# One instruction over two neighbouring PSUM banks for U and W of two heads, in an attention and mixture-of-experts layer

## The chip, the cores and the metric

The kernel runs on one core of a Trainium2 chip. The metric is the device time of one execution, in microseconds (us). Three timed runs of the kernel before took 779.86, 780.18 and 781.47 us; the median is 780.18. An engine of the core is named as the profile names it: PE (TensorE, matmuls), PEld (its weight loads), DVE (VectorE), ACT (ScalarE), POOL (GpSimd), SP (SyncE, which here only issues DMAs).

## What is computed

One layer over x of shape (4, 1024, 128): a layer norm, then attention of 16 heads of 8 dimensions, then a mixture of 8 experts of which each token takes two, both added to x. What bears on the change is the attention. It has no softmax:

```python
s = jnp.einsum('bhtd,bhsd->bhts', q, k)
s = s - s.mean(axis=-1, keepdims=True)
mad = jnp.abs(s).mean(axis=-1, keepdims=True) + 1e-06
s = s / mad * score_gain
s = jnp.where(causal[None, None], s, -1000.0)
r = jnp.maximum(s, 0.0) ** POWER          # POWER = 4
att = r / (r.sum(axis=-1, keepdims=True) + 1e-06)
y = jnp.einsum('bhts,bhsd->bhtd', att, v)
```

So a score matters only where it is positive, to the fourth power, and the scale of a row is applied to its result at the end.

## The kernel before

The 64 pairs of batch and head are worked in 16 quads of four heads. A quad has 12 units (`STEPS`): a unit is one tile of 128 keys against one block of up to 512 queries. Tiles that the causal mask cuts are shortened: in a quad six units have 512 columns, two have 384, two 256 and two 128. The units of 256 and 128 columns are called narrow (`NARROW`); the other eight of a quad are wide. There are 192 units in all (`ALL`), of which 128 are wide.

For unit n the engines do the following, each in its own order, tied by semaphores.

- PE makes "pieces" (line 1072): scores of parts above the diagonal, needed only for the mean absolute score. DVE (line 1334) or ACT (line 840) sums the positive part of each. Which of the two takes a piece, and how many pieces a unit has, is written out by hand in `PLAN`.
- PE makes the scores of the unit's four heads (line 1081), in the order `HEADS[n]`, which is (0, 1, 2, 3) or (1, 0, 3, 2). In a wide unit each head takes a PSUM bank of 512 float32 for itself; in a narrow one two heads share a bank.
- ACT makes U = max(score, 0) from PSUM into SBUF (line 848 wide, one head each; line 851 narrow, two heads at once).
- DVE makes W = max(score, 0) * U, the square, from PSUM and U (line 1342 wide, one head each; line 1346 narrow, two heads at once). W ends the use of the score's bank, and `w_done` counts it.
- POOL clears what the mask cuts (`affine_select`, line 682). Two heads at a time W is squared in place, by POOL (line 693) or by ACT (line 869), as `by_pool` says.
- Two units later (`AVLAG`) PE multiplies W by V and U by a selecting vector (`average`, line 996, 16 matmuls of a unit), into the bank `acc`.
- Between its scores and its averages PE takes at most two steps of the experts (`FFN_AT`, lines 1011, 1027, 1031, 1036), which ACT and DVE evacuate; `WITHOUT` and `TWICE` say which units have no step or two.

PSUM has eight banks. Bank 7 is `acc`; the other seven (`NBANK`) are one ring. `takers` lists everything that takes a bank in the order in which PE comes to it (pieces, scores, steps of the experts), and the k-th taker gets bank k mod 7 (`PLACE`). Before PE writes a bank, `wait_bank` waits until the taker seven places ahead has been read for the last time. U and W have four buffers each (`NU`).

Every engine works strictly in the order of its program: a PE instruction that waits for a bank holds back every PE instruction behind it.

Of the kernel before, what the change touches and what calls it, by code (L numbers as in the profile page):

```python
# [5 lines left out]
F32 = mybir.dt.float32  # L6
BF16 = mybir.dt.bfloat16
I32 = mybir.dt.int32
ALU = mybir.AluOpType
ACT = mybir.ActivationFunctionType  # L10
AX = mybir.AxisListType.X

P = 128
# [5 lines left out]
HALF = 512  # L19
# [15 lines left out]
def layer_kernel(nc, x, w_attn, b_attn, w_proj, b_proj, score_gain, gate_w, gate_b, w_expert, out):  # L35
# [20 lines left out]
    NS = len(STEPS)  # L56
    LOW = [max(0, P * j - HALF * c) for c, j in STEPS]
    DIAG = [P * j >= HALF * c for c, j in STEPS]
    NARROW = [2 * (HALF - lo) <= HALF for lo in LOW]
# [7 lines left out]
    for g in range(4):  # L67
        short = []
        for n in range(TB - 1):
            k, w = P * (n + 1), T - P * (n + 1)  # L70
# [6 lines left out]
        while short:  # L77
            a = short.pop(0)
# [23 lines left out]
    HEADS = [(1, 0, 3, 2) if (PIECE_AT[n][-1][0] % 2 == 0) else (0, 1, 2, 3) for n in range(ALL)]  # L102
# [6 lines left out]
    NU, AVLAG = 4, 2  # L109
# [35 lines left out]
    NBANK = 7  # L145
# [7 lines left out]
    PLACE = {who: k for k, who in enumerate(takers)}  # L153
# [15 lines left out]
    ctx = ExitStack()  # L169
    with ctx:  # L170
# [88 lines left out]

        xt = [xt_all[:, 2 * i:2 * i + 2, :] for i in range(NXT)]  # L260

        bank = [ctx.enter_context(nc.psum_tensor(f"bank{i}", [P, 2, HALF], F32)) for i in range(4)]


        c_pool, c_vec, c_tile = sem("constants_pool"), sem("constants_vec"), sem("tile_constants")
# [68 lines left out]
        U = [tmp(f"U{i}", [P, 4, HALF]) for i in range(NU)]  # L334
# [17 lines left out]
        x_v = x.rearrange("b (t p) c -> p (b t) c", p=P)  # L352
        out_v = out.rearrange("b (t p) c -> p (b t) c", p=P)
        y_v = ys_d[0:TOPK * N].rearrange("(k t p) c -> p k t c", k=TOPK, p=P)
        flat = [bk[:, :, :].rearrange("p a n -> p (a n)") for bk in bank]
        row = lambda v: v.rearrange("(a n) -> a n", a=1)
        s_q = s_d.rearrange("k (q g) t -> q k g t", g=4)

# [13 lines left out]
        def score(n, k):  # L372

            w = HALF - LOW[n % NS]
            if not NARROW[n % NS]:
                return bank_of("score", 4 * n + k)[:, 0:w]
            return bank_of("score", 4 * n + k % 2)[:, k // 2 * (HALF // 2):k // 2 * (HALF // 2) + w]

        def score_pair(n, r):

            return bank_of("score", 4 * n + r).rearrange("p (g t) -> p g t", g=2)[:, :, 0:HALF - LOW[n % NS]]

        piece = lambda m: bank_of("piece", m)
        acc = bank[3][:, 1, :]
# [323 lines left out]
        def _(act):  # L708
# [113 lines left out]
            for n in range(ALL + AVLAG + 2):  # L822
# [10 lines left out]
                if n < ALL:  # L833
                    for m, e in PIECE_AT[n]:
                        if e == "A":
                            act.wait_ge(p_ready, m + 1)
                            k_th, at = PIECE_COUNT[m]["A"], 0
                            wait(act, p_used["A"], k_th - 1)
                            for g, _, _, w, col in PIECES[m % NP]:
                                last = act.activation(junk["A"][k_th % 2][:, at:at + w], piece(m)[:, at:at + w], ACT.Relu,  # L840
                                                      accum_out=msum[:, m // NP, g, col:col + 1])
                                at += w
                            last.then_inc(p_used["A"], 1)
                    w = HALF - LOW[n % NS]
                    wait(act, used, n - NU + 1)
                    for k, g in enumerate(HEADS[n]) if not NARROW[n % NS] else ():
                        act.wait_ge(s_ready, 4 * n + k + 1)
                        act.activation(U[n % NU][:, g, 0:w], score(n, k), ACT.Relu).then_inc(u_ready, 1)  # L848
                    for k, g in enumerate(HEADS[n][0:2]) if NARROW[n % NS] else ():
                        act.wait_ge(s_ready, 4 * n + k + 3)  # L850
                        act.activation(U[n % NU][:, g::2, 0:w], score_pair(n, k), ACT.Relu).then_inc(u_ready, 2)  # L851
                    for kind, i in FFN_AT[n]:
                        evacuate(kind, i)
                    for b in side(n, S_SQUARE):
                        act.wait_ge(fin_v, NSC * b + 1)
                        act.activation(fw[:, 2, :], fw[:, 1, :], ACT.Square, scale=gsign[:, 4:5]).then_inc(fin_v, 1)
                        act.wait_ge(fin_v, NSC * b + 2)
                        act.activation(fw[:, 1, :], fw[:, 2, :], ACT.Square, scale=SMALL ** 0.5).then_inc(fin_v, 1)
# [20 lines left out]
        def _(pe):  # L879
# [177 lines left out]
            for n in range(ALL + AVLAG):  # L1057
                q, par = n // NS, n // NS % 2
                if n < ALL:
# [16 lines left out]
                                    last.then_inc(p_ready, 1)  # L1076
                    (c, j), lo = STEPS[n % NS], LOW[n % NS]
                    for k, g in enumerate(HEADS[n]):
                        if k < 2 or not NARROW[n % NS]:
                            wait_bank(pe, "score", 4 * n + k)  # L1080
                        pe.matmul(score(n, k), KS[par][in_rows[g % 2], g // 2, P * j:P * (j + 1)],  # L1081
                                  QS[par][in_rows[g % 2], g // 2, HALF * c + lo:HALF * (c + 1)], start=True, stop=True).then_inc(s_ready, 1)
# [56 lines left out]
        def _(vec):  # L1139
# [187 lines left out]
            for n in range(ALL):  # L1327
# [9 lines left out]
                        last.then_inc(p_used["V"], 1)  # L1337
                w = HALF - LOW[n % NS]
                wait(vec, used, n - NU + 1)
                for k, g in enumerate(HEADS[n]) if not NARROW[n % NS] else ():  # L1340
                    vec.wait_ge(u_ready, 4 * n + k + 1)
                    vec.scalar_tensor_tensor(W[n % NU][:, g, 0:w], score(n, k), 0.0,  # L1342
                                             U[n % NU][:, g, 0:w], ALU.max, ALU.mult).then_inc(w_done, 1)
                for k, g in enumerate(HEADS[n][0:2]) if NARROW[n % NS] else ():
                    vec.wait_ge(u_ready, 4 * n + 2 * k + 2)
                    vec.scalar_tensor_tensor(W[n % NU][:, g::2, 0:w], score_pair(n, k), 0.0,  # L1346
# [72 lines left out]
```

## Time and profile before

| | |
|---|---|
| median of three timed runs | 780.18 us |
| profiled execution, first to last instruction (its span) | 788.9 us |
| PE busy | 728.0 us (92%) |
| DVE busy | 674.6 us (86%) |
| ACT busy | 632.4 us (80%) |
| POOL busy | 586.0 us (74%) |
| U of wide units, line 848 | 512 instructions, 251.5 us |
| W of wide units, line 1342 | 512 instructions, 300.7 us |

The page gives no time of the profiled execution other than its span, which is 8.7 us above the median of the timed runs. Busy times of different engines overlap, so they don't add to the span. Matmuls are pipelined and their ends are modelled: PE being busy does not mean that PE does all it could. The units run from about 62 us to about 766 us of the span; ahead of that lie the layer norm, the projections and the routing, behind it the last scaling and the output.

### The profile page before, as it was taken

The page shows a single profiled execution, that of the slowest core. Times are in us where ns is not written, and L with a number is a line of the kernel's source. Part 1 is how long each engine was busy: PE and PEld are TensorE (multiplying, and loading weights), DVE is VectorE, ACT ScalarE, POOL GpSimd, SP SyncE. Part 2 cuts the span into 40 slices and gives each one's busy share as a digit, 9 for nine tenths or more (in the row PEclk, how much of TensorE's full clock was granted, in tenths as well). Part 3 has the DMA queues.
Part 4 walks back from the last instruction along what each step waited for, and adds up shares of the span by engine and source line. Part 5 has one row for each costly group of instructions (what it writes and reads, how often), then busy time and mean ns, then how long its engine had stood idle before and what let it go on. Part 6 is the DMA issues. An engine that isn't in the chain of part 4 may idle for free.

```text
span 788.9 us, 17943 instructions
## 1 busy us (share of the span) xinstructions
PE 728.0 (92%) x5853; PEld 339.1 (43%) x5853; DVE 674.6 (86%) x1962; ACT 632.4 (80%) x1374; POOL 586.0 (74%) x594
## 2 busy tenths in 40 slices
PE   7878797788999999999999999999999999998995
PEld 6632121223445454444545435453535555452225
DVE  7669898889889889898888898889988888889982
ACT  3777988879888878888888878888888887788870
POOL 4015778676998979697878888787978879698770
PEclk9997989789999999999999999999999999999798
DMA  9876122166244534232533434152234523320388
GB/s 262 282 209 220 38 70 67 33 163 178 37 120 148 146 91 101 77 111 72 152 102 112 118 111 124 26 155 99 47 116 136 154 86 99 106 66 22 76 107 169
DMA packets 58350, 90.86 MB, mean 115 GB/s; under 512 B 8961, under 2 KB 41345, under 8 KB 58257
## 3 DMA queue, kind: packets, MB, share of 16 engines
q1 hardware_dynamic: 43200, 75.21, 33.8%
q0 software_dynamic: 10784, 12.53, 7.0%
q10 hardware_dynamic: 4272, 1.98, 0.9%
q8 instruction: 47, 0.77, 0.4%
q14 instruction: 47, 0.38, 0.2%
HBM read 61.29 MB, written 28.06 MB: 113 GB/s over the span
## 4 chain that ended last, share of the span: by engine, by line
PE 53%; ACT 14%; POOL 13%; DVE 11%; issue 6%; DMA 2%; another core or an unknown queue 0%; DVEq 0%; SPq 0%; ACTq 0%; POOLq 0%
PE bank L996 21%; ACT U L848 7%; POOL W L693 7%; PE bank L1031 6%; DVE W L1342 6%; PE bank L1072 5%; PE bank L1011 5%; PE bank L1081 5%; PE bank L1036 4%; ACT W L869 3%; POOL W L682 2%; DVE junk_V L1334 2%; POOL weighted_y L657 2%; PE bank L920 2%; POOL sorted_x L632 2%
## 5 line engine op out<-in xcount | busy, mean ns | idle before, releaser
L1342 DVE SCALAR_TENSOR_TENSOR W<-bank,U 128x512 f32<-128x512 f32 (+1 forms) x512 | 300.7, 649 | 24.2 <-ACT U L848 18.7
L693 POOL TENSOR_TENSOR W<-W 128x1024 f32<-128x1024 f32 (+3 forms) x216 | 304.0, 1420 | 21.6 <-DVE W L1342 10.4
L996 PE MATMUL bank<-W,VS 128*10 128x512 f32 (+3 forms) x1536 | 299.7, 512 | 19.4 <-ACT W L869 8.0
L996 PE MATMUL bank<-U,usel 128*10 128x512 f32 (+3 forms) x1536 | 296.2, 510 | 0.0
L848 ACT ACTIVATE U<-bank 128x512 f32<-128x512 f32 (+1 forms) x512 | 251.5, 591 | 32.3 <-PE bank L1081 24.7
L1334 DVE TENSOR_SCALAR_CACHE_REDUCE junk_V<-bank 128x128 bf16<-128x128 f32 (+3 forms) x493 | 220.7, 493 | 50.4 <-PE bank L1072 40.6
L869 ACT ACTIVATE W<-W 128x1024 f32<-128x1024 f32 (+3 forms) x168 | 148.1, 904 | 8.5 <-POOL W L682 7.3
L682 POOL TENSOR_SCALAR_AFFINE_SELECT W<-W 128x512 f32<-128x512 f32 x127 | 81.5, 641 | 83.9 <-DVE W L1342 49.2
L1081 PE MATMUL bank<-QS,KS 48*128 48x512 bf16 (+3 forms) x768 | 133.7, 333 | 9.8 <-DVE W L1342 6.8
L840 ACT ACTIVATE junk_A<-bank 128x512 bf16<-128x512 f32 (+2 forms) x147 | 82.1, 563 | 55.6 <-PE bank L1072 46.6
L1072 PE MATMUL bank<-KS,QS 48*128 48x512 bf16 (+3 forms) x640 | 95.1, 327 | 6.3 <-DVE junk_V L1334 3.7
L996 PEld LDWEIGHTS bank<-U,usel 128*10 128x10 f32 x1536 | 60.1, 92 | 89.1 <-issue 82.0
L996 PEld LDWEIGHTS bank<-W,VS 128*10 128x10 f32 x1536 | 64.9, 101 | 72.4 <-issue 37.7
L1072 PEld LDWEIGHTS bank<-KS,QS 48*128 48x128 bf16 x640 | 29.1, 95 | 143.6 <-issue 109.9
L657 POOL DMA_INDIRECT weighted_y<-yb,row_to x78 | 77.6, 995 | 15.0 <-issue 12.5
L1011 PE MATMUL bank<-xT,wb 128*128 128x256 f32 x312 | 77.2, 391 | 2.8 <-DVE zT L1297 2.3
L1031 PE MATMUL bank<-zT,wb 128*128 128x256 f32 x312 | 77.6, 392 | 2.2 <-DVE zT L1297 1.6
L1081 PEld LDWEIGHTS bank<-QS,KS 48*128 48x128 bf16 x768 | 51.6, 95 | 53.9 <-DVE W L1342 30.6
L632 POOL DMA_INDIRECT sorted_x<-xn_row,pos x64 | 62.4, 976 | 16.2 <-issue 14.7
L1346 DVE SCALAR_TENSOR_TENSOR W<-bank,U 128x256 f32<-128x256 f32 (+1 forms) x128 | 65.2, 550 | 3.2 <-ACT U L851 2.2
L1031 PEld LDWEIGHTS bank<-zT,wb 128*128 128x128 f32 x312 | 56.2, 190 | 21.0 <-issue 10.6
L1011 PEld LDWEIGHTS bank<-xT,wb 128*128 128x128 f32 x312 | 56.3, 190 | 20.5 <-issue 13.2
(166 smaller groups left out, 666.5 us busy)
## 6 DMA issues: line engine op xcount, KB each, us to landing
wb<-in_experts SPq DMA_DIRECT2D x39, 707.0 KB
qk_parts<-parts SPq DMA_DIRECT2D x8, 768.0 KB, 6.0
KS<-qk_parts SPq DMA_DIRECT2D x192, 32.0 KB
QS<-qk_parts SPq DMA_DIRECT2D x192, 32.0 KB
xt_all<-sorted_x SPq DMA_DIRECT2D x39, 130.0 KB
sorted_x<-xt_all SPq DMA_DIRECT2D x3, 1300.0 KB, 12.1
xn_row<-weighted_y POOLq DMA_DIRECT2D x6, 512.0 KB, 6.5
v_stationary<-vb SPq DMA_DIRECT2D x4, 640.0 KB, 5.0
```

Of the source, the lines that this page charges most:

```text
L657: pool.indirect_dma_start(ys_d, bass.IndirectOffsetOnAxis(row_to[k][:, m:m + 1], 0), yb[k][:, m, :], None).then_inc(fy[k], 16)
L682: pool.affine_select(out=slot[:, :, 0:P], in_=slot[:, :, 0:P], compare_op=ALU.is_ge, fill=0.0, base=0, pattern=[[0, 4], [1, P]], channel_m ...
L693: pool.tensor_tensor(some, some, some, ALU.mult).then_inc(r_ready[n % NU], 1)
L848: act.activation(U[n % NU][:, g, 0:w], score(n, k), ACT.Relu).then_inc(u_ready, 1)
L869: act.activation(some, some, ACT.Square).then_inc(r_ready[y % NU], 1)
L996: last = pe.matmul(acc[32 * g:32 * g + VW, lo:HALF], usel[:, :] if of_u else VS[q % 2][:, j, :, g], (U if of_u else W)[n % NU][:, g, 0:HAL ...
L1011: last = pe.matmul(bank_of(part, k)[:, h * R:(h + 1) * R], w[:, at + h * P:at + (h + 1) * P], moving, start=True, stop=True)
L1031: last = pe.matmul(to[:, at:at + R], w[:, in_w:in_w + P], zT[k % 2][:, i % 2, h, :], start=(h == 0), stop=(h == 1))
L1072: last = pe.matmul(piece(m)[:, at[j]:at[j] + w], QS[par][in_rows[g % 2], g // 2, P * t:P * (t + 1)], KS[par][in_rows[g % 2], g // 2, k:k + ...
L1081: pe.matmul(score(n, k), KS[par][in_rows[g % 2], g // 2, P * j:P * (j + 1)], QS[par][in_rows[g % 2], g // 2, HALF * c + lo:HALF * (c + 1)] ...
L1334: last = vec.tensor_scalar(junk["V"][k_th % 2][:, at:at + w], piece(m)[:, at:at + w], 0.0, None, ALU.max, ALU.add, accum_out=msum[:, m // ...
L1342: vec.scalar_tensor_tensor(W[n % NU][:, g, 0:w], score(n, k), 0.0, U[n % NU][:, g, 0:w], ALU.max, ALU.mult).then_inc(w_done, 1)
```

## The change

The PSUM tensor is declared once over all eight banks, so that an access may run over two banks. A new helper `scores_at` gives for a wide unit its two pairs of heads (0, 1) and (2, 3): where the banks of a pair are neighbours, one access over both; where the first lies in bank 6 and the second in bank 0, two accesses as before. ACT and DVE make U and W with one instruction per access. ACT waits for the scores of both heads of a pair, also where the pair is split. DVE waits for the U of what it reads. The semaphores are raised by the number of heads, so all counts stay. In wide units PE still makes the scores in the order `HEADS[n]`, but puts head g in place g of the unit, where before it took the places in the order of `HEADS[n]`. Narrow units are as they were.

```diff
-        bank = [ctx.enter_context(nc.psum_tensor(f"bank{i}", [P, 2, HALF], F32)) for i in range(4)]
+        banks = ctx.enter_context(nc.psum_tensor("banks", [P, NBANK + 1, HALF], F32))
+        bank = [banks[:, 2 * i:2 * i + 2, :] for i in range(4)]
...
+        def scores_at(n):
+
+            out = []
+            for first in (0, 2):
+                at, w = PLACE["score", 4 * n + first] % NBANK, HALF - LOW[n % NS]
+                if at + 1 < NBANK:
+                    out.append((slice(first, first + 2), 2, banks[:, at:at + 2, 0:w]))
+                else:
+                    out += [(slice(k, k + 1), 1, banks[:, at_k:at_k + 1, 0:w]) for k, at_k in ((first, at), (first + 1, 0))]
+            return out
...
-                    for k, g in enumerate(HEADS[n]) if not NARROW[n % NS] else ():
-                        act.wait_ge(s_ready, 4 * n + k + 1)
-                        act.activation(U[n % NU][:, g, 0:w], score(n, k), ACT.Relu).then_inc(u_ready, 1)
+                    for heads, count, some in scores_at(n) if not NARROW[n % NS] else ():
+                        act.wait_ge(s_ready, 4 * n + (heads.stop + 1) // 2 * 2)
+                        act.activation(U[n % NU][:, heads, 0:w], some, ACT.Relu).then_inc(u_ready, count)
...
                     for k, g in enumerate(HEADS[n]):
+                        if not NARROW[n % NS]:
+                            k = g
                         if k < 2 or not NARROW[n % NS]:
                             wait_bank(pe, "score", 4 * n + k)
...
-                for k, g in enumerate(HEADS[n]) if not NARROW[n % NS] else ():
-                    vec.wait_ge(u_ready, 4 * n + k + 1)
-                    vec.scalar_tensor_tensor(W[n % NU][:, g, 0:w], score(n, k), 0.0,
-                                             U[n % NU][:, g, 0:w], ALU.max, ALU.mult).then_inc(w_done, 1)
+                for heads, count, some in scores_at(n) if not NARROW[n % NS] else ():
+                    vec.wait_ge(u_ready, 4 * n + heads.stop)
+                    vec.scalar_tensor_tensor(W[n % NU][:, heads, 0:w], some, 0.0,
+                                             U[n % NU][:, heads, 0:w], ALU.max, ALU.mult).then_inc(w_done, count)
```

## Rows read from the trace of the kernel before

**Rows 1.** Part 1 of the page: busy time, share of the span, instructions.
```profile
PE 728.0 (92%) x5853; PEld 339.1 (43%) x5853; DVE 674.6 (86%) x1962; ACT 632.4 (80%) x1374; POOL 586.0 (74%) x594
```
**Rows 2.** Stretches of the span: length, then busy us of each engine (instructions), granted clock.
```profile
core 0: us, PE busy (x) PEld busy (x) DVE busy (x) ACT busy (x) POOL busy (x), PEclk, DMA share, GB/s
62.00:250.00 188.00, 164.65 (x1305) 56.86 (x1305) 165.75 (x483) 163.10 (x338) 143.65 (x143) 0.89 0.35 102
250.00:710.00 460.00, 449.02 (x3788) 224.89 (x3790) 408.73 (x1136) 382.82 (x875) 380.83 (x379) 1.00 0.38 106
710.00:766.00 56.00, 50.73 (x431) 13.80 (x427) 51.09 (x142) 47.89 (x106) 46.02 (x42) 0.88 0.44 72
```
**Rows 3.** Chain that ended last, by line: 62 to 250, 250 to 710, 710 to 766 us.
```profile
by line: PE bank L996 22.4%; ACT U L848 11.5%; issue 9.2%; DVE W L1342 7.6%; ACT W L869 7.2%; POOL sorted_x L632 6.7%; POOL W L693 6.3%; PE bank L1072 5.9%; PE bank L1081 4.3%; POOL W L682 3.4%; DVE junk_V L1334 3.3%; PE bank L1011 2.0%; DM
...
by line: PE bank L996 25.3%; PE bank L1031 10.0%; POOL W L693 7.9%; PE bank L1011 7.7%; PE bank L1072 6.5%; ACT U L848 6.0%; PE bank L1081 5.7%; PE bank L1036 5.6%; issue 5.0%; DVE W L1342 4.8%; POOL weighted_y L657 2.6%; POOL W L682 1.9%; 
...
by line: DVE W L1342 20.2%; PE bank L996 16.5%; ACT U L848 10.6%; issue 10.0%; POOL W L693 7.9%; DVE junk_V L1334 7.3%; ACT W L869 6.1%; PE bank L1081 5.0%; POOL W L682 3.5%; PE bank L1072 3.3%; DVE W L1346 3.1%; ACT junk_A L840 2.8%; POOL 
```
**Rows 4.** Timeline, 265 to 270 us: start, us, engine, line, count [idle before <-releaser].
```profile
265.72 2.06 ACT L848 ACTIVATE U<-bank 128x512 f32<-128x512 f32 x4 [0.93 <-PE bank L1081]
...
266.42 2.48 DVE L1342 SCALAR_TENSOR_TENSOR W<-bank,U 128x512 f32<-128x512 f32 x4
...
268.60 0.69 PE L1081 MATMUL bank<-QS,KS 48*128 48x384 bf16 x4
...
268.96 0.09 PEld L1081 LDWEIGHTS bank<-QS,KS 48*128 48x128 bf16 x1 [0.26 <-issue]
...
269.23 1.99 PE L1011 MATMUL bank<-xT,wb 128*128 128x256 f32 x8
```
**Rows 5.** Groups by line and shape, whole span: busy us, mean ns | idle before.
```profile
L1342 DVE SCALAR_TENSOR_TENSOR W<-bank,U 128x512 f32<-128x512 f32 x384 | 238.3, 682 | 16.7 <-ACT U L848 12.3 <-issue 2.1
L848 ACT ACTIVATE U<-bank 128x512 f32<-128x512 f32 x384 | 198.9, 619 | 28.9 <-PE bank L1081 24.7 <-PE bank L996 3.6 <-issue 0.5
L848 ACT ACTIVATE U<-bank 128x384 f32<-128x384 f32 x128 | 52.7, 506 | 3.4 <-remote 3.2
L1346 DVE SCALAR_TENSOR_TENSOR W<-bank,U 128x512 f32<-128x512 f32 x64 | 41.0, 683 | 0.9 <-ACT U L851 0.9
L1346 DVE SCALAR_TENSOR_TENSOR W<-bank,U 128x256 f32<-128x256 f32 x64 | 24.2, 418 | 2.3 <-ACT U L851 1.3 <-issue 0.2 <-PE bank L996 0.2
```
**Rows 6.** Lines 724 (ACT) and 1278 (DVE), over two banks: ns min/median/max.
```profile
L724 ACT ACTIVATE xnT_all<-bank x4: 1012/1020/1023, 14.0 to 31.4; 128x1024 f32<-128x1024 f32 x4
...
L1278 DVE TENSOR_SCALAR parts<-bank,gsign,bq_s x2: 1344/1344/1344, 57.5 to 59.5; 128x1024 bf16<-128x1024 f32 x2
```
**Rows 7.** Waits, 62 to 250 us: who waited for whom, us in total, times, longest.
```profile
PEld bank L1081 <- DVE W L1342: 15.1, 33, 0.8
...
PEld bank L1072 <- DVE W L1342: 13.4, 15, 1.7
...
PE bank L1081 <- DVE W L1342: 3.8, 16, 0.6
```
**Rows 8.** Waits, 250 to 710 us, the same columns.
```profile
DVE W L1342 <- ACT U L848: 14.9, 40, 0.9
...
PEld bank L1081 <- DVE W L1342: 10.6, 27, 0.5
...
PEld bank L1072 <- DVE W L1342: 5.5, 8, 0.9
...
PE bank L1081 <- DVE W L1342: 2.0, 10, 0.2
```
**Rows 9.** Line 1342 between 710 and 766 us: who waited for it (us, times).
```profile
  PEld bank L1072: 6.0, 6
  PEld bank L1081: 5.0, 13
...
  PE bank L1081: 1.0, 4
```

More of the change, by code:

```diff
@@ L354, in layer_kernel @@
         y_v = ys_d[0:TOPK * N].rearrange("(k t p) c -> p k t c", k=TOPK, p=P)
-        flat = [bk[:, :, :].rearrange("p a n -> p (a n)") for bk in bank]
+        flat = [bk.rearrange("p a n -> p (a n)") for bk in bank]
         row = lambda v: v.rearrange("(a n) -> a n", a=1)
```

## The prediction

> **What bounds the kernel now.** I read the shares of busy time first [rows 1]: PE 92%, DVE 86%, ACT 80%. An average over stages can't say which engine a change has to relieve, so the stretches come next [rows 2]. Between 250 and 710 us PE is busy 449.02 of 460 us (98%), DVE 408.73 (89%), ACT 382.82 (83%): a middle in which PE has 11 us of idle time in all. Ahead of it (62 to 250) PE is busy 164.65 of 188 (88%), and DVE 165.75, as much; behind it (710 to 766) PE and DVE stand at 91% each. The chain that ended last says the same [rows 3]: in the middle the PE lines 996, 1031, 1011, 1072, 1081 and 1036 are 60.8% of it, U 6.0% and W 4.8%; in the first stretch PE's four lines are 34.6%, U 11.5%, W 7.6%; in the last W alone is 20.2%, U 10.6%, PE 24.8%. So PE is what ends last over most of the run. The change gives PE nothing to do less; it touches ACT and DVE, which PE waits for in places.
>
> Then I looked at one unit to see how PE waits for them [rows 4]. The four U start at 265.72, the four W at 266.42, 0.70 later, about a first U (0.62, [rows 5]) and a handover of 0.08. The W run without a gap until 266.42 + 2.48 = 268.90. PE has begun the next unit's scores at 268.60 but holds its last weight load back until 268.96, 0.06 after the last W, and the step of the experts follows at 269.23. That last W is what PE was waiting for, and what set it was U's latency, not DVE's load.
>
> **The change, part by part.** *How many.* There are 128 wide units with two pairs each, 256 pairs. Going through the order of `takers` modulo seven, the first head of 43 pairs falls on bank 6, so these stay two instructions. 213 pairs become one instruction on each engine: 213 fewer on ACT and on DVE, 85 units wholly paired and 43 with one pair.
>
> *Engine time saved.* ACT: four U take 2.06 [rows 4], one 0.62 [rows 5], so start to start is (2.06 - 0.62)/3 = 0.48. One over two banks isn't in the trace for this line. From 384 to 512 columns U goes from 506 to 619 ns, 0.88 ns a column, which gives 0.62 + 512 x 0.88 = 1.07 for 1,024; line 724, a copy over two banks by ACT, took 1.02 [rows 6]. I take 1.03, nearer to the measured one. It then occupies ACT for 1.03 less the overlap 0.14 = 0.89 to 0.90, against 0.96: 0.06 saved a pair. DVE: four W 2.48, one 0.68, so 0.60 each; the narrow form goes from 418 to 683 ns for 256 columns more, 1.035 ns a column [rows 5], so a pair lasts 0.68 + 0.53 = 1.21, or 1.34 if it is as slow as line 1278 over two banks [rows 6]. I take 1.21, since line 1346 is the same operation; it occupies DVE for 1.13 against 1.20, 0.07 saved. In all 213 x 0.06 = 13 us of ACT and 213 x 0.07 = 15 us of DVE.
>
> *What becomes later.* In a unit like that of [rows 4], with U's start as zero: before, the W of heads 0 to 3 end at 1.38, 1.98, 2.58 and 3.18. After, U of the first pair ends at 1.03, its W starts at 1.11 and ends at 2.32; the second starts at 1.11 + 1.13 = 2.24 (its U is done at 0.90 + 1.03 = 1.93) and ends at 3.45. So the banks of heads 0 to 3 come free 0.94, 0.34, 0.87 and 0.27 later. I take 0.28 for the last of a unit and 0.34 for the first pair. At 1.34 for a pair of W the last would be 0.53 later; where DVE comes to W more than 0.42 after the first U (so that U's pair is there anyway), the last W ends 0.14 earlier. The wait of ACT for a second score and the other order of places cost nothing I can see: PE makes two scores of a pair side by side.
>
> The Trainium skill has a rule on either side of this, in "Perfetto Trace Analysis", section "Optimizing Scalar/DVE Operations": grouping operations helps throughput if the engine is saturated, but where ScalarE or VectorE are not saturated and cause bubbles on other engines, breaking instructions up lets work complete sooner. It gives some 125 ns of overhead to a DVE instruction on PSUM, by which DVE would save an estimated 213 x 0.125 = 27 us. By the first half the sum would be a gain, by the second a loss.
>
> *What that costs PE.* Middle: 27 weight loads of scores waited for W there and 8 of pieces [rows 8]. At 27 x 0.28 + 8 x 0.34 = 10.3 us if each is lost whole. The chain is PE's for 61% by the lines that the row shows, and smaller PE lines are cut off; I take 0.7, 7.2 us. From below: PE itself had run dry in only 10 of those waits [rows 8], the others being weight loads held while earlier matmuls still ran; 10 x 0.28 = 2.8. From above: each of the some 82 wide units of the middle pays 0.28, 23 us. Outer stretches: 33 + 13 loads of scores and 15 + 6 of pieces [rows 7, 9], 46 x 0.28 + 21 x 0.34 = 20.0; PE is about a third of the chain there: 6.7, between nothing and 20.
>
> *What ACT and DVE give back on the chain.* U saves 0.06 of 0.96 (6%), W 0.07 of 1.20 (6%), in 213 of 256 pairs: 5% of their time on the chain. In the middle 10.8% of 460 = 50 us, in the first stretch 19.1% of 188 = 36, in the last 30.8% of 56 = 17 [rows 3]; 103 us x 0.05 = 5 us. This holds only where blocks of U or W stand whole on the chain, so nothing to 5; I take 5, because the shifts above are not all on it.
>
> *Other engines.* POOL's mask and the squares of a pair come 0.28 to 0.34 later too. Averages use them two units later, and PE, itself held up by then, finds them as ready as before: nothing, and if that cover is gone, part of the high end below. ACT is done with its U 0.1 earlier, which brings the experts' evacuations forward, but PE hardly waits for these.
>
> *Sum.* 7.2 + 6.7 - 5 = +9 us. Against the profiled execution: 788.9 + 9 = 798 us of span; that execution is 8.7 us above the median of the timed runs, a difference that I keep, so 780.2 + 9 = 789 us.
>
> **The rivals.** *DVE is the bound, and the change is faster.* If scores come early enough that U waits behind pieces or DVE behind its own queue, every pair shortens the cycle by 0.07. For it: DVE is at 88 to 91% in the outer stretches, and W is the largest line of the chain in the last one [rows 2, 3]. Against it: in the middle DVE idled 40 times for U, 14.9 us [rows 8], and that wait grows from 0.6 to 1.03 a unit. It decides where more than about half of the wide units have W starting over 0.42 behind the first U. Half of the 15 us is then gained: 773; all of it would be 765. The grouping half of the Trainium skill's rule, in the section named above, is this rival.
>
> *Absorbed.* The loads wait, but PE is still working off matmuls, so only the dry waits count: 10 in the middle, 16 ahead of it and 4 behind [rows 7, 8, 9], 30 x 0.28 = 8.4, of which the outer ones again by a third: 2.8 + 1.9 = 4.7, against the 5 given back. 780. For it: PE's idle time at line 1081 is a fifth of that of its loads (2.0 against 10.6). Against it: where the load is late the matmul behind it and all that follows are late as well, as at 268.96 and 269.23 [rows 4].
>
> *Worse.* The shift is lost in all waits of all three stretches, 10.3 + 20.0 = 30, or the W pair costs as much as line 1278: 810. For it: in the outer stretches DVE is nearly full, and idle time put ahead of a W can't be made up. Against it: U and W do get shorter.
>
> *It does not do what it says.* Only 43 of 256 pairs are split, so this has no weight of its own.
>
> **How the numbers follow.** Likeliest, slower through later banks: 0.52, 789 us, its own range 783 to 800. Absorbed: 0.12, 780. Faster: 0.22, around 773. Worse: 0.14, above 800. About 0.2% (1.6 us, the spread of the three runs) is what a measurement can tell: faster 0.22, same 0.12, slower 0.66. The range that leaves out 2 in 10 takes in the faster case down to its middle and a part of the worse one: 773 to 804.
>
> **What would show it.** In the profile after: lines 848 and 1342 with 213 fewer instructions each; pairs of 1.03 and 1.21 us (1.34 would raise the sum); the start of W about 1.1 us behind U's, not 0.7; more and longer waits of the loads of lines 1081 and 1072 for W; PE's busy share in the middle under 98%; DVE's idle time ahead of W well above the 14.9 us of the middle. I am wrong if PE's waits for W don't grow though W starts later, or if the middle stretch isn't longer; and wrong on the mechanism if the middle is unchanged and the time went to the outer stretches.

## The result, and the profile after

The changed kernel took 799.09 us (median of four runs, 796.01 to 799.95) against 780.25: 1.0233 times as long, 95% interval 1.0211 to 1.0255. A second series gave 797.24 and 1.0206 (1.0171 to 1.0241). So it is slower by 16 to 19 us, where 9 were forecast: the direction was right and the size half of what it is.

One thing about the ground on which the forecast stood comes first. The execution whose trace was read before had a span of 788.9 us. A second trace of the same kernel has 779.9. The first one lost most of its 9 us at the beginning, between 62 and 250 us: PE did 1305 matmuls there [rows 2], the second trace 1369. The middle is the same in both. The busy time of the engines in the first two stretches, of the kernel before, second trace, answers to [rows 2] (columns as there):

```profile
core 0: us, PE busy (x) PEld busy (x) DVE busy (x) ACT busy (x) POOL busy (x), PEclk, DMA share, GB/s
62.00:250.00 188.00, 169.71 (x1369) 60.94 (x1367) 172.38 (x503) 169.56 (x353) 150.99 (x151) 0.89 0.38 112
250.00:710.00 460.00, 450.06 (x3794) 223.23 (x3792) 409.22 (x1132) 382.92 (x871) 380.76 (x376) 1.00 0.38 103
```

All that follows compares with this second trace where a span matters. As stretches don't hold the same work in two kernels, the next table goes by units: from the start of the first score matmul of unit 0 to that of unit 48, of 48 to 174, and of 174 to 191, in us, from the starts of the score matmuls in each trace.

| kernel | units 0 to 48 | 48 to 174 | 174 to 191 | span |
|---|---|---|---|---|
| before, first trace | 173.1 | 472.4 | 55.8 | 788.9 |
| before, second trace | 165.3 | 471.8 | 55.5 | 779.9 |
| changed, first trace | 168.1 | 484.6 | 56.9 | 794.3 |
| changed, second trace | 168.0 | 484.8 | 56.8 | 796.1 |

The middle, in which PE had almost no idle time, is where 13 of the 16 us of span went; 2.7 went at the beginning, 1.3 at the end, and ahead of unit 0 the changed kernel was 0.8 shorter. A fraction of one or two us in the last stretch says little: kernels whose code is the same there came out between 53 and 56.

The page's first part of the changed kernel, to be set against [rows 1]:

```profile
PE 718.2 (90%) x5853; PEld 331.8 (42%) x5853; DVE 661.7 (83%) x1749; ACT 623.2 (78%) x1161; POOL 586.5 (74%) x594
```

DVE and ACT have 213 instructions less each and are busy 13 and 9 us less, as the change meant. Now the middle, units 48 to 174, as one stretch: first the kernel before (second trace), then the changed one.

```profile
227.00:699.00 472.00, 462.15 (x3917) 232.78 (x3913) 419.47 (x1168) 393.10 (x902) 391.32 (x392) 1.00 0.39 107
```
```profile
227.20:711.80 484.60, 463.33 (x3918) 230.37 (x3916) 412.20 (x1035) 388.00 (x767) 391.40 (x391) 1.00 0.38 104
```

PE does the same matmuls in both (3917 and 3918), at full granted clock, and is busy as long. What grew is its idle time: from 9.9 to 21.3 us. DVE and ACT do their work in 7 and 5 us less, and the stretch is 12.6 longer all the same. What PE waited for in these two stretches (us in total, times, longest), the kernel before first:

```profile
PE bank L996 <- POOL W L693: 3.0, 7, 0.9
...
PE bank L1081 <- DVE W L1342: 1.6, 8, 0.2
...
PE bank L1011 <- DVE W L1342: 0.3, 2, 0.2
```
```profile
PE banks L1095 <- DVE W L1356: 10.0, 27, 0.9
PE banks L1008 <- POOL W L705: 2.6, 7, 0.6
...
PE banks L1048 <- DVE W L1356: 2.1, 3, 1.0
...
PE banks L1023 <- DVE W L1356: 1.2, 3, 0.8
```

PE's idle time for W went from 1.9 to 13.3 us. That is 11.4 more, and all its idle time grew by 11.4; its waits for POOL's squares did not grow.

The groups of the two merged lines in the changed kernel, by shape (busy us, mean ns of one | idle before), answer to [rows 5]:

```profile
L1356 DVE SCALAR_TENSOR_TENSOR W<-banks,U 128x1024 f32<-128x1024 f32 x159 | 188.8, 1219 | 40.0 <-ACT U L860 37.1 <-PE banks L1008 0.4
L860 ACT ACTIVATE U<-banks 128x1024 f32<-128x1024 f32 x159 | 156.9, 1029 | 32.0 <-PE banks L1095 31.0
L1356 DVE SCALAR_TENSOR_TENSOR W<-banks,U 128x768 f32<-128x768 f32 x54 | 49.7, 952 | 9.3 <-ACT U L860 9.0
```

A pair of 1,024 columns takes 1.03 us on ACT and 1.22 on DVE: an access over two banks costs what its columns cost. DVE stood idle 37.1 us for the U of such pairs, where the whole shape of 512 columns had 12.3 [rows 5].

Who waited for whom between 250 and 710 us, in the changed kernel (us in total, times, longest), answers to [rows 8]:

```profile
DVE W L1356 <- ACT U L860: 36.6, 57, 1.5
...
PEld banks L1095 <- DVE W L1356: 22.8, 41, 1.2
...
PE banks L1095 <- DVE W L1356: 9.4, 25, 0.9
PE banks L1048 <- DVE W L1356: 2.1, 3, 1.0
...
PE banks L1023 <- DVE W L1356: 1.2, 3, 0.8
```

The chain of waiting can be read from top to bottom: DVE waits for U 36.6 us, not 14.9; the score's weight loads wait for W 41 times and 22.8 us, not 27 times and 10.6; and PE itself has run dry for W (no matmul left to work off) at line 1095 in 9.4 us, not 2.0. One row goes the other way: the loads of pieces, which had waited 8 times and 5.5 us for W [rows 8], wait twice and 0.6 us (`PEld banks L1084`).

The same unit as in [rows 4], in the timeline of the changed kernel:

```profile
259.21 1.94 ACT L860 ACTIVATE U<-banks 128x1024 f32<-128x1024 f32 x2 [1.05 <-PE banks L1095]
...
260.37 2.35 DVE L1356 SCALAR_TENSOR_TENSOR W<-banks,U 128x1024 f32<-128x1024 f32 x2 [0.75 <-ACT U L860]
...
261.66 0.39 PE L1084 MATMUL banks<-KS,QS 48*128 48x512 bf16 x3
...
261.89 0.33 PE L1095 MATMUL banks<-QS,KS 48*128 48x384 bf16 x2
...
262.78 0.34 PE L1095 MATMUL banks<-QS,KS 48*128 48x384 bf16 x2 [0.56 <-DVE W L1356]
```

The first W starts 1.16 us behind the first U (before: 0.70), and the last ends 3.51 behind it (before: 3.18). Before, PE got the last two banks one after the other and was held at the last alone; here it has two scores at 261.89 and then stands until the second pair of W is done at 262.72, as the other two want the banks of that pair.

### The profile page after: what moved, and what is told of

The parts are those of the page before. It is cut to its first block, busy times and chain, and to the rows that moved or that the text cites. A ratio compares the mean times of both kernels' runs of the same rounds, so it can differ in the third digit from the quotient of the medians.

```text
span 794.3 us, 17736 instructions
## 1 busy us (share of the span) xinstructions
PE 718.2 (90%) x5853; PEld 331.8 (42%) x5853; DVE 661.7 (83%) x1749; ACT 623.2 (78%) x1161; POOL 586.5 (74%) x594
## 4 chain that ended last, share of the span: by engine, by line
PE 49%; DVE 17%; ACT 13%; POOL 10%; issue 8%; DMA 1%; DVEq 0%; ACTq 0%; SPq 0%; POOLq 0%
PE banks L1008 20%; DVE W L1356 12%; ACT U L860 7%; POOL W L705 6%; PE banks L1023 5%; PE banks L1043 5%; PE banks L1095 5%; PE banks L1084 5%; PE banks L1048 4%; ACT W L881 2%; POOL W L694 2%; DVE junk_V L1348 1%; POOL weighted_y L669 1%; ACT junk_A L852 1%; PE banks L932 1%
## 5 line engine op out<-in xcount | busy, mean ns | idle before, releaser
L1356 DVE SCALAR_TENSOR_TENSOR W<-banks,U 128x1024 f32<-128x1024 f32 (+3 forms) x299 | 288.7, 1008 | 53.8 <-ACT U L860 50.5
L1008 PE MATMUL banks<-W,VS 128*10 128x512 f32 (+3 forms) x1536 | 298.3, 510 | 10.5 <-ACT W L881 5.1
L1008 PE MATMUL banks<-U,usel 128*10 128x512 f32 (+3 forms) x1536 | 294.8, 508 | 0.0
L860 ACT ACTIVATE U<-banks 128x1024 f32<-128x1024 f32 (+3 forms) x299 | 238.7, 861 | 38.0 <-PE banks L1095 36.8
L1348 DVE TENSOR_SCALAR_CACHE_REDUCE junk_V<-banks 128x128 bf16<-128x128 f32 (+3 forms) x493 | 220.3, 492 | 42.9 <-PE banks L1084 41.1
L1095 PE MATMUL banks<-QS,KS 48*128 48x512 bf16 (+3 forms) x768 | 126.3, 334 | 34.0 <-DVE W L1356 32.6
L852 ACT ACTIVATE junk_A<-banks 128x512 bf16<-128x512 f32 (+2 forms) x147 | 81.9, 560 | 59.7 <-PE banks L1084 59.4
L1084 PE MATMUL banks<-KS,QS 48*128 48x512 bf16 (+3 forms) x640 | 93.7, 325 | 2.9 <-DVE parts L1292 1.6
L669 POOL DMA_INDIRECT weighted_y<-yb,row_to x78 | 77.6, 995 | 14.9 <-issue 12.1
L1084 PEld LDWEIGHTS banks<-KS,QS 48*128 48x128 bf16 x640 | 28.9, 94 | 138.1 <-issue 115.0
L1023 PE MATMUL banks<-xT,wb 128*128 128x256 f32 x312 | 77.1, 390 | 4.5 <-DVE zT L1311 2.1
L1043 PE MATMUL banks<-zT,wb 128*128 128x256 f32 x312 | 77.5, 391 | 2.4 <-DVE zT L1311 2.1
L644 POOL DMA_INDIRECT sorted_x<-xn_row,pos x64 | 62.5, 976 | 16.3 <-issue 15.4
L1023 PEld LDWEIGHTS banks<-xT,wb 128*128 128x128 f32 x312 | 56.1, 189 | 22.3 <-issue 14.9
## 6 DMA issues: line engine op xcount, KB each, us to landing
sorted_x<-xt_all SPq DMA_DIRECT2D x3, 1300.0 KB, 11.9
```

The costliest lines, as they stand in the source:

```text
L860: act.activation(U[n % NU][:, heads, 0:w], some, ACT.Relu).then_inc(u_ready, count)
L1008: last = pe.matmul(acc[32 * g:32 * g + VW, lo:HALF], usel[:, :] if of_u else VS[q % 2][:, j, :, g], (U if of_u else W)[n % NU][:, g, 0:HAL ...
L1023: last = pe.matmul(bank_of(part, k)[:, h * R:(h + 1) * R], w[:, at + h * P:at + (h + 1) * P], moving, start=True, stop=True)
L1043: last = pe.matmul(to[:, at:at + R], w[:, in_w:in_w + P], zT[k % 2][:, i % 2, h, :], start=(h == 0), stop=(h == 1))
L1084: last = pe.matmul(piece(m)[:, at[j]:at[j] + w], QS[par][in_rows[g % 2], g // 2, P * t:P * (t + 1)], KS[par][in_rows[g % 2], g // 2, k:k + ...
L1348: last = vec.tensor_scalar(junk["V"][k_th % 2][:, at:at + w], piece(m)[:, at:at + w], 0.0, None, ALU.max, ALU.add, accum_out=msum[:, m // ...
```

## The experiments

The theory (A): U and W of two heads in one instruction end together and later, so PE gets banks later, and as PE takes everything in order, it loses that time. The rivals: (B) an access over two PSUM banks costs more than two over one; (C) the loss is in the order of places and in ACT's wait for two scores; and, once (A) stood, whether every merged pair costs its share or only those for which PE is waiting. All are compared with the kernel before in the same series.

**The kernel before, again**, without an edit.

> The kernel before, once more, for a second trace of it. The first trace has a span of 788.9 us, though the timed runs took 780 us: either the profiled execution was an unlucky one (then this span is near 779 us and the stretch from 62 to 250 us is shorter by some 8 to 10 us, since the units after number 48 ran at 2.6% less time each than in the kernel after), or profiling stretches this kernel (then the span is near 789 us again).

Measured: 780.39 us, ratio 0.9993 (0.9975 to 1.0010), span 779.9. The first trace was the unlucky one.

**Places and waits only.**
```diff
-                if at + 1 < NBANK:
+                if False:
...
-                    out += [(slice(k, k + 1), 1, banks[:, at_k:at_k + 1, 0:w]) for k, at_k in ((first, at), (first + 1, 0))]
+                    out += [(slice(k, k + 1), 1, banks[:, at_k:at_k + 1, 0:w]) for k, at_k in ((first, at), (first + 1, (at + 1) % NBANK))]
```

> The changed kernel with every pair of heads split into two instructions: the new order of places and ACT's wait for both scores of a pair stay, nothing is merged. Theory A (banks come free later because U and W of two heads end together): about 780 us, within 2 us of before. Rival C (the loss is in the order of places and in ACT's wait for the second score): most of the 19 us, 793 to 799 us.

Measured: 782.12 us, ratio 1.0024 (1.0009 to 1.0038). Rival C explains some 2 us of the 19, by the interval at most 3. The prediction had cost this at nothing.

**U alone merged, and W alone merged.**
```diff
-        def scores_at(n):
+        def scores_at(n, by):
...
-                if at + 1 < NBANK:
+                if at + 1 < NBANK and by == "A":     # the other kernel: by == "V"
```

> Only U is made for two heads by one instruction; W stays one head each. By the measured durations all four W start and end about 0.41 us later (U of a pair 1.03 against 0.61), and ACT is relieved by 11 us. Theory A: the last bank of a unit comes free later than in the changed kernel (0.41 against 0.3 us), that of heads 0 and 2 much earlier (0.41 against 0.9): if the last bank decides, as much as the change or more, 797 to 805 us; if the banks of heads 0 and 2 decide, about half, 785 to 792 us. Rival B (a PSUM access over two banks by DVE is what costs): 780 us or less.

> Only W is made for two heads by one instruction; U stays one head each. The first W then starts 0.48 us later (two U of 0.48 apart), banks of heads 0 to 3 come free about 1.0, 0.4, 0.9 and 0.35 us later, DVE is relieved by 13 us. Theory A: as much as the whole change, 795 to 803 us, whichever bank decides. Rival (what costs is ACT's long U, in which its other work waits): near 782 us.

Measured: U alone 794.16 us, ratio 1.0194 (1.0153 to 1.0235); W alone 803.56, ratio 1.0305 (1.0274 to 1.0336). Each half of the change loses. W alone loses more than both together, which fits its later start: there the first W starts 1.22 us behind the first U, in the changed kernel 1.16 (medians of the middle's units of 512 columns), and ACT isn't relieved. In the kernel with U alone every W reads one bank, and it loses 13.6 us: rival B is out for DVE, and the 1.03 us of a pair of U had excluded it for ACT.

**A wait alone.** Nothing merged, but the first W of a pair waits for both U:
```diff
-                    vec.wait_ge(u_ready, 4 * n + k + 1)
+                    vec.wait_ge(u_ready, 4 * n + k // 2 * 2 + 2)
```

> The kernel before with nothing merged; only DVE's first W of each pair of heads in wide units waits until U of both heads is there. That puts the first W 0.48 us later (the distance of two U) where DVE had been waiting for U, and all four banks of such a unit 0.48 us later; no engine time is saved. Theory A (late banks): by the 13.6 us that a shift of 0.42 us cost in the kernel with U alone merged, 0.48/0.42 x 13.6 = 16, 793 to 800 us. Rival B (it is the access over two PSUM banks that costs): 780 us.

Measured: 796.75 us, ratio 1.0204 (1.0176 to 1.0233). This is the change's loss without the change: the same instructions as before, only later. The loads wait about as long in total between 250 and 710 us as in the changed kernel, in more and shorter waits; PE's own idle time grows less:

```profile
DVE W L1342 <- ACT U L848: 36.9, 62, 1.5
PEld bank L1081 <- DVE W L1342: 22.3, 54, 0.5
PE bank L1081 <- DVE W L1342: 5.5, 24, 0.3
```

Its units 48 to 174 take 485.8 us, 14.0 more than before. PE's idle time for W makes 6.0 of these, and another 6.0 are busy time of PE with the same matmuls (462.0 before, 468.0 here). As the ends of matmuls are modelled, that split is not firm.

**A release alone.** Nothing merged and no W later, but PE takes the bank of a head only when W of both heads of the pair is done:
```diff
-                return w_done, n + 1 + (n % 4 + 1) * NARROW[n // 4 % NS]
+                return w_done, (n // 2 * 2 + 2) if not NARROW[n // 4 % NS] else n + 1 + n % 4 + 1
```

> The kernel before with nothing merged and no W later; only PE's wait for a score's bank in wide units is for the W of both heads of the pair, so the banks of heads 0 and 2 count as free 0.60 us later, those of heads 1 and 3 as before. If the late last bank is all that costs: 780 to 782 us. If the banks of heads 0 and 2 cost too, by the difference between W alone merged (23 us, heads 0 and 2 0.9 to 1.0 later, the last 0.39) and U alone merged (13.6 us, all 0.42): 785 to 790 us.

Measured: 786.23 us, ratio 1.0079 (1.0048 to 1.0110). The banks of heads 0 and 2 cost too, about a third of the loss; in its trace 2.5 us of it lie in units 48 to 174, where the change lost 12.8. Between 250 and 710 us the loads waited 31 times and 15.2 us, PE itself 5.3:

```profile
PEld bank L1081 <- DVE W L1342: 15.2, 31, 1.1
PE bank L1081 <- DVE W L1342: 5.3, 11, 0.8
```

**Three lists of 24 units.** U and W merged in the listed wide units only, all others as before:
```diff
+        PAIRED = [...]
...
+                    for heads, count, some in scores_at(n) if n in PAIRED else ():
...
+                    for k, g in enumerate(HEADS[n]) if not NARROW[n % NS] and n not in PAIRED else ():
```

> U and W merged only in 24 wide units (38 pairs) in which, in the trace of the kernel before, the first W starts over 0.4 us after the first U is done, because DVE is still at earlier work; all other units as before. Theory A: U of the pair is there in time, the last W ends 0.14 us earlier, nothing is lost: 778 to 781 us. Rival (each merged pair costs its share of the 19 us, wherever it stands): 780.6 + 38 x 19/213 = 784 us.

> U and W merged only in 24 other wide units (38 pairs too), units between 48 and 144 in which the first W follows the first U within 0.13 us and the next unit's scores start within 0.08 us of the W that frees their bank. Theory A: each loses between the shift of the last W (0.33 us) and 0.53 us (seen after unit 56): 24 x 0.33 to 0.53 = 8 to 13 us, 788 to 794 us. Rival (each merged pair costs its share, wherever it stands): 784 us, as in the list of late units.

> U and W merged only in 24 further wide units (42 pairs), in which the first W follows the first U within 0.13 us as in the units of the list that lost, but whose banks were wanted again only 0.2 to 3.5 us after they came free in the trace of the kernel before, so that by that trace the delays of 0.33 to 0.94 us reach PE in almost none of them (0.3 us in all). Narrow form of theory A (only units lose whose bank PE is already waiting for): 780 to 782 us. Wide form (the W that comes later also holds back DVE's next work, and what hangs on that, so every unit loses in which DVE waits for U): as the 38 pairs of the other list, 42 x 4.7/38 = 5.2 us, 785 to 786 us.

Measured: the units in which DVE comes late 780.07 us, ratio 0.9995 (0.9981 to 1.0010); the units for whose banks PE was waiting 785.19, ratio 1.0058 (1.0041 to 1.0075); the units with slack 780.93, ratio 0.9989 (0.9972 to 1.0006). About the same number of merged pairs (38, 38, 42), and only one of the three costs anything. So it is not the merging that costs, and not lateness as such either (in the list with slack W starts as late), but lateness where PE wants the bank at once or, as the last two runs below show, before the delay is over. My price of 8 to 13 us for the losing list was too high: it lost 4.7, 0.20 us a unit, less than the 0.33 by which the last W is late. In its trace the dry waits of PE between 250 and 710 us show it, those of the list with slack don't. The losing list first, the list with slack second (line 1361 is the merged W, 1365 the single one):

```profile
PEld banks L1100 <- DVE W L1361: 14.7, 23, 1.2
PE banks L1100 <- DVE W L1361: 7.0, 18, 0.9
```
```profile
PEld banks L1100 <- DVE W L1365: 9.7, 25, 0.5
...
PE banks L1100 <- DVE W L1365: 2.1, 10, 0.2
PEld banks L1100 <- DVE W L1361: 1.4, 6, 0.5
```

**One pair of the two.**
```diff
-                if at + 1 < NBANK:
+                if at + 1 < NBANK and first:          # the other kernel: and not first
```

> U and W merged for the second pair of heads only (108 pairs), the first pair stays one head each. The first W starts as early as before; the last W ends 0.11 us later, the bank of head 2 comes free 0.7 us later. From the runs so far all banks later cost about 33 us for each us (13.6 for 0.42, 16.2 for 0.48) and the banks of heads 0 and 2 alone 10 (5.8 for 0.60): 3.6 for the last, 2.9 for head 2, so about 6.5 us, 784 to 789 us. Rival (each merged pair costs its share): 19 x 108/213 = 9.6 us, 790 us.

> The converse: U and W merged for the first pair of heads only (105 pairs). The first W starts 0.41 us later, heads 1, 2 and 3 come free 0.34 us later, head 0 0.94 us later. By the same prices 0.34 x 33 = 11 and 2.9 for head 0: about 14 us, 791 to 798 us. Rival (each merged pair costs its share): 9.4 us, 790 us, as with the second pair alone.

Measured: second pair alone 792.94 us, ratio 1.0150 (1.0116 to 1.0184); first pair alone 792.65, ratio 1.0154 (1.0123 to 1.0185). They came out equal, so my prices, which told them apart, failed on the whole. By stretch they hold roughly in the middle (6.5 and 14 forecast) and fail outside it: the second pair alone costs 4.4 us in the first 48 units, 6.1 in the middle, 2.2 behind; the first pair alone 2.0, 10.7 and nothing. What makes the second pair so dear in the outer stretches I didn't find out.

**The changed kernel, again.**

> The changed kernel once more, for a second trace on the same chip as the others: the first trace, of 794.3 us, was the shortest of four runs. Expected 797 to 800 us, with the stretch from unit 48 to unit 174 some 13 us longer than in the second trace of the kernel before, as in the first trace of the changed one.

Measured: 797.24 us, span 796.1, the middle 484.8 us.

**U ahead of ACT's piece.** The converse: nothing merged, and U earlier than in the kernel before, in the wide units in which ACT has a piece to sum. `act_pieces()` is the loop over ACT's pieces, as it was:
```diff
+                    later = not NARROW[n % NS]          # third kernel: n in a list of 40 units
+                    if not later:
+                        act_pieces()
...
                         act.activation(U[n % NU][:, g, 0:w], score(n, k), ACT.Relu).then_inc(u_ready, 1)
+                        if later and k == 1:            # second kernel: k == 3
+                            act_pieces()
```

> The kernel before with nothing merged, but in the 55 wide units in which ACT sums a piece, it makes U of the first two heads ahead of that piece (0.6 us, and 0.2 us for its sum) and not behind it. U then starts up to 0.6 us earlier and the first W 0.3 to 0.4 us, until DVE's own piece holds it; the piece's bank comes free 0.8 to 1.0 us later. Theory A in the other direction (the time from the scores to the last W bounds those units in the kernel before too): the units of the losing list paid 0.20 us each (4.7 us in 24) for a W 0.33 us later, and 30 of such units have a piece on ACT: 30 x 0.35 x 0.6 = 6 us back, 773 to 777 us. Rival (the kernel before sits at PE's own bound and only a loss shows): 780 us. Rival (the piece's bank is what PE waits for next): 783 us or more.

> As the run before it, but with U of all four heads ahead of ACT's piece; the piece's bank comes free 1.5 to 2 us later, U of heads 2 and 3 don't wait for the piece. Theory A: U no longer limits W, so as much as with two heads ahead, 773 to 777 us, unless the piece's bank is then missing; in that case it falls behind the run with two, 778 to 785 us.

> As the first, but only in the 30 of the 55 units whose next scores start within 0.08 us of the W that frees their bank. Theory A: nearly all of the gain of the first run, 774 to 777 us, since the other units have slack; rival (the gain, if there is one, comes from elsewhere): half or less of it.

Measured: two U ahead in all 55 units 781.77 us, ratio 1.0021 (1.0008 to 1.0033); four ahead 790.08, ratio 1.0121 (1.0101 to 1.0141); two ahead in the 30 units that PE waits for (of the 40 listed, 30 have a piece on ACT) 778.71, ratio 0.9984 (0.9968 to 0.9999). The 6 us did not come, and with all 55 units a loss of 1.6, where the rival of the piece's bank expected 3 or more. What PE waited for in units 48 to 174 shows why: with two U ahead its idle time for W falls from 1.9 to 0.7 us, and 3.2 us for ACT's piece come in its place, with four ahead 12.7 at the same line (226.27 to 699.76 and 230.41 to 709.55 us):

```profile
PE bank L1019 <- ACT junk_A L843: 3.2, 9, 0.5
```
```profile
PE bank L1019 <- ACT junk_A L843: 12.7, 11, 1.5
```

There were only 1.9 us of such idle time to win. In the middle of the kernel with 30 units U of 24 such units starts 0.36 us sooner after the scores and the first W 0.32, but the last W only 0.06 (means over these units, from the two traces), because U of heads 2 and 3 now stand behind the piece; and units 48 to 174 take 471.6 us, against 471.8. That agrees with (A), in which the last W counts, but doesn't prove that an earlier last W would give time back: no kernel here made the last W earlier without making a piece's bank later. With four U ahead, where that bank comes free later still, the kernel loses 10 us. The 1.6 us by which the third kernel is shorter are at the edge of what these runs tell, and lie outside the middle; it is the only one here whose interval is below the kernel before.

**The rest of the middle.** The three lists account for 7.0 us of the middle's 12.8 (5.1, 1.4 and 0.5 between units 48 and 174). The 25 wide units of the middle in none of them, alone, and together with the losing list; the edit is that of the lists.

> U and W merged only in the 25 wide units between 48 and 174 that are in none of the three lists (39 pairs): in 21 of them PE came to one of the banks 0.1 to 0.85 us after it was free in the kernel before, in four at once. Of the 12.8 us that the middle of the changed kernel lost the three lists account for 7.0 (5.1, 1.4, 0.5). Theory A (a unit loses what its banks' lateness exceeds their slack by, and these losses add): the other 5.8, so 784 to 788 us. Rival (the losses of the lists don't add; merging in units that follow each other uses up slack that one unit alone has): 780 to 783 us here.

> U and W merged in the 24 units of the losing list and in these 25, in none else (77 pairs). If the losses add and the middle's loss is in these units: 4.7 + 5.8 = 10.5, 789 to 793 us, with the stretch of units 48 to 174 at 481 to 484 us. If slack is used up only where all wide units are merged: 785 to 788 us.

Measured: the 25 units 786.45 us, ratio 1.0078 (1.0053 to 1.0103); both lists 792.19, ratio 1.0150 (1.0125 to 1.0176). Units 48 to 174 take:

| merged units | number | 48 to 174, us | more than before |
|---|---|---|---|
| none | 0 | 471.8 | |
| losing list | 24 | 476.9 | 5.1 |
| the 25 others | 25 | 478.4 | 6.6 |
| both | 49 | 483.7 | 11.9 |
| list with slack | 24 | 473.2 | 1.4 |
| late units | 11 of the 24 | 472.3 | 0.5 |
| all | 84 | 484.6 | 12.8 |

The losses add (5.1 + 6.6 = 11.7), and 49 of the 84 wide units hold nearly all that the middle lost. Of the 25 units only four are among those for whose banks PE was waiting before; in the others it came to the bank on which it was closest 0.1 to 0.85 us after it was free. In 14 of these 21 the second pair of heads is one instruction, and PE wanted the bank of head 2 only 0.2 to 0.92 us after its W; a merged pair frees that bank 0.93 later (3.51 instead of 2.58 behind the first U). Between 250 and 710 us the waits of the kernel with both lists are nearly those of the changed kernel:

```profile
PEld banks L1100 <- DVE W L1361: 22.1, 39, 1.2
PE banks L1100 <- DVE W L1361: 8.3, 24, 0.9
PE banks L1053 <- DVE W L1361: 2.0, 3, 0.8
```

## Why the prediction was right or wrong

- *How many, and what an instruction costs.* Right: 213 fewer on each engine; a pair of U 1.03 us (1.03 forecast), a pair of W 1.22 (1.21).
- *Engine time saved.* 13 us of DVE busy time, as the page shows (15 forecast), 9 of ACT (13 forecast). The middle grew all the same.
- *What becomes later.* Right in kind and nearly in size: the last W 0.33 later in the unit shown (0.28 forecast), of which 0.05 is the longer handover from U to W, 0.13 us and not 0.08 to 0.10.
- *ACT's wait for a second score, and the order of places, cost nothing.* Wrong by some 2 us (1.0024).
- *What it costs PE in the middle.* Wrong, and this is the step that failed: 7.2 us, less its part of the 5 given back, 4.7 in all, where 12.8 were lost. The mechanism was the one forecast, the term was mis-sized. Its first price, 10.3 us of longer waits of the loads, came out nearly right. All loads together waited 15.4 us for W in the middle before (227 to 699 us, first block) and 25.6 after (227.2 to 711.8):

```profile
PEld bank L1081 <- DVE W L1342: 9.4, 27, 0.5
...
PEld bank L1072 <- DVE W L1342: 5.5, 8, 0.9
...
PEld bank L1081 <- DVE W L1346: 0.5, 2, 0.2
```
```profile
PEld banks L1095 <- DVE W L1356: 24.5, 44, 1.2
...
PEld banks L1084 <- DVE W L1356: 0.6, 2, 0.4
...
PEld banks L1095 <- DVE W L1360: 0.5, 2, 0.2
```

That is in part luck: the waits at the scores grew by 15 us, and those of the pieces, forecast to grow, fell by 5. What made the term too small is the factor 0.7, PE's share of the chain. The rest of the chain was no cover. U and W (lines 848 and 1342) were 9.9% of the chain in the middle before, and 18.5% after (lines 860 and 1356), and PE's idle time for W grew by 11.4 us, more than the whole 10.3 (the rows are cut off at their ends):

```profile
by line: PE bank L996 25.1%; PE bank L1031 9.4%; POOL W L693 9.0%; PE bank L1011 7.1%; PE bank L1072 6.2%; PE bank L1036 5.9%; PE bank L1081 5.4%; ACT U L848 5.4%; issue 4.9%; DVE W L1342 4.5%; POOL weighted_y L657 2.5%; POOL W L682 2.3%; A
```
```profile
by line: PE banks L1008 22.3%; DVE W L1356 11.0%; PE banks L1023 7.7%; POOL W L705 7.5%; ACT U L860 7.5%; PE banks L1043 7.1%; issue 7.0%; PE banks L1048 6.2%; PE banks L1084 5.6%; PE banks L1095 5.5%; POOL weighted_y L669 2.0%; POOL W L694
```

The count was wrong too: 27 waits at the scores became 44. Units in which PE came to a bank less than 0.9 us after it was free weren't counted, and they hold near half of the loss: the 25 others, of which 21 are such units, lost 6.6 us, the losing list 5.1. Both bounds that stood there held, 2.8 from below and 23 from above.
- *What ACT and DVE give back.* Wrong: 5 us were taken off, half of it in the middle. The time of U and W on the chain did not shrink by 5% there but nearly doubled, by the rows above. As I read it, a U or W stood on the chain because PE waited for its end, and merged it ends later. No kernel with merged pairs has a middle shorter than the 471.8 us of the kernel before.
- *Other engines.* Right for POOL's squares: PE's idle time for them at the averages was 3.0 us before and 2.6 after.
- *The outer stretches.* About right by their sum, 4 us net of what was given back (2.7 and 1.3 measured). The runs with one pair show that the account behind it doesn't hold there, so this is luck.
- *The base.* The prediction kept the distance of 8.7 us between the profiled execution and the timed runs as if profiling caused it. It was one long execution. That didn't shift the forecast, but its waits between 62 and 250 us belonged to an execution that others don't repeat.
- *The rivals.* "Faster, DVE is the bound" failed on the condition that it was given: W starts more than 0.4 us behind the end of the first U in about 25 of 128 units, not in half, and merging there is neither gain nor loss (0.9995). "Absorbed" holds for 24 units with slack (0.9989), not for the kernel. "Worse" had the middle nearer than the forecast (10.3 against 12.8 lost), but its 20.0 in the outer stretches did not come, nor the slow pair of W. 213 pairs were merged, as counted.
- The Trainium skill's rule weighed in the prediction, "Perfetto Trace Analysis", section "Optimizing Scalar/DVE Operations", has two halves. The second says that breaking instructions up may help where an engine that isn't saturated causes bubbles on another. The runs agree with it from the other side: DVE is busy 89% of the middle, and making its instructions larger raised PE's idle time for W from 1.9 to 13.3 us. The Trainium skill states there an overhead of some 125 ns for a DVE instruction on PSUM. The runs show about half for one instruction less: two W of 512 columns start 0.60 us apart, two pairs 2.35 - 1.22 = 1.13, so a pair saves 2 x 0.60 - 1.13 = 0.07 us.

## What to carry to other kernels

Before instructions are merged, ask who waits for the first result and for the first buffer that they free: here a merged instruction handed over everything at its end, and PE, which takes everything in order, stood until then, whatever the merging engines saved. Where the waiting engine is busy nearly all the time (98% here), don't discount such waits by its share of the chain: here the lines that took the rest were the very wait. Count also the buffers that were free only a little before they were wanted. The price of a single unit stays rough: the losing list paid 0.20 us a unit for a W 0.33 us later. In this kernel merging was free where its input was there late anyway or its output wasn't wanted before the delay was over, and that could be read unit by unit from the trace, as the lists showed.

## What the runs showed of the hardware that was not expected

An access of ACT or DVE over two neighbouring PSUM banks ran at the rate of one bank: 1,029 and 1,219 ns for 1,024 columns, against 619 and 682 for 512, so 0.80 and 1.05 ns for each column of the second bank, where within a bank it was 0.88 and 1.04 [rows 5]. A merged U is followed by a W 0.13 us after its end, in the kernel before a single one after 0.10 (medians over the wide units of the middle). And one execution of an unchanged kernel was 9 us longer than another at the same granted clock (0.89 on average in the stretch where it lost most of them), so that a single trace is not a base.
